# Router gates spread over two tiles' gaps, two expert units ahead of the router, scores of the second lot by sigmoid

### Which function is being tuned?

```python
# layer 0: linear attention, then a mixture of experts; each with a residual and a layernorm
x = _layernorm(x + _L0_attn_ref(x, W_qkv, W_out))
# _L0_ffn_ref (16 experts, top 2, one shared):
logits = xf @ gate_w.T
scores = sigmoid(logits)
_, topk_idx = top_k(logits + expert_bias, 2)
topk_w = take_along_axis(scores, topk_idx);  topk_w /= topk_w.sum(-1) + 1e-10
for e in range(16):
    h = silu(xf @ w1[e].T + b1[e]) * (xf @ w3[e].T + b3[e])
    y += gatew[:, e] * (h @ w2[e].T + b2[e])
y += (silu(xf @ sw1.T + sb1) * (xf @ sw3.T + sb3)) @ sw2.T + sb2
x = _layernorm(x + y)
x = _layernorm(x + _L1_attn_ref(x))   # convolution, gated scan, gelu MLP
x = _layernorm(x + _L1_ffn_ref(x))    # ternary weights
# in all: x of 8 x 1024 x 128, float32
```

### Which lines change?

Four things are moved or altered. The steps of lot 0's gates go behind the third and fourth group of the last tile but one (steps 0 to 6, and 7 to 11) and the first and second group of the last tile (12 to 18, of which 12 and 13 hold nothing, and 19 to 23); their scores on ScalarE are made one tile earlier, and their turning on TensorE stands behind the third group. In the last attention tile the normalisation of the tile before stands between the last `by_query` and its `over_keys`. On TensorE the first two expert units' products up come right behind the last `by_query`, and the router of tile NF - 2 behind them; on ScalarE the logits, the scores of lot 1 and the copy follow the second Silu. The scores of lot 1 are made with Sigmoid instead of exp, add and reciprocal.

```diff
 
 
         GATE_OPS = 24
+        FIRST_GATES = {(NF - 2, 2): (0, 7), (NF - 2, CH - 1): (7, 12), (NF - 1, 0): (12, 19), (NF - 1, 1): (19, GATE_OPS)}
         GATES_FROM, GATES_OVER = (None, 1, 58), (None, 20, 10)
 
 
...
 
                 at = slice(CH * LOTS[lot][0] * E, CH * LOTS[lot][1] * E)
                 act.wait_ge(s("logit_done"), LOTS[lot][1])
-                if lot == 2:
-                    a.activation(late_b, logits[:, at], ACT.Sigmoid).then_inc(s("scores_done"), 1)
+                ge(act, s("g_parts"), 0 if lot == 2 else lot)
+                scores = late_b if lot == 2 else g_b[:, 0:lot_chunks[lot] * E]
+                if lot:
+                    a.activation(scores, logits[:, at], ACT.Sigmoid).then_inc(s("scores_done"), 1)
                     return
-                ge(act, s("g_parts"), lot)
-                scores = g_b[:, 0:lot_chunks[lot] * E]
-                if lot == 0:
-
-                    a.activation(scores, logits[:, at], ACT.Exp, scale=-1.0).then_inc(s("score_step"), 1)
-                    act.wait_ge(s("score_step"), 1)
-                    a.activation(scores, scores, ACT.Ln, bias=one_c[:]).then_inc(s("score_step"), 1)
-                    act.wait_ge(s("score_step"), 2)
-                a.activation(scores, logits[:, at] if lot else scores, ACT.Exp, scale=-1.0).then_inc(s("scores_done"), 1)
+
+                a.activation(scores, logits[:, at], ACT.Exp, scale=-1.0).then_inc(s("score_step"), 1)
+                act.wait_ge(s("score_step"), 1)
+                a.activation(scores, scores, ACT.Ln, bias=one_c[:]).then_inc(s("score_step"), 1)
+                act.wait_ge(s("score_step"), 2)
+                a.activation(scores, scores, ACT.Exp, scale=-1.0).then_inc(s("scores_done"), 1)
 
             for t in range(NF):
                 more = t + 1 < NF
+                if t == NF - 2:
+                    gate_scores(0)
                 if t == NF - 1:
-                    gate_scores(0)
                     split_tokens(0)
                 ahead = t + 2 < NF
                 if t < NO:
...
             a.activation(two_gates(0), gate_bank(2), ACT.Copy).then_inc(s("gateT_done"), 1)
             act.wait_ge(s("gateT_ps"), 2)
             a.activation(gateT[2][0:PARTS * KP, :], gate_bank(3, 1), ACT.Copy).then_inc(s("gateT_done"), 1)
-            evac_logits(NF - 2)
-            gate_scores(1)
-            keep_x1(NF - 2)
 
 
             def high(v):
...
                     ge(act, s("up_done"), v + 1 - DEEP)
                     a.activation(silu[v % DEEP], bank[:, v % 2, :], ACT.Silu,
                                  bias=vcol("b1", u) if u < PAIRS else vcol("sb1")).then_inc(s("silu_done"), 1)
+                if v == 1:
+                    evac_logits(NF - 2)
+                    gate_scores(1)
+                    keep_x1(NF - 2)
                 if 0 < v <= UNITS * NF:
                     high(v - 1)
                 if u == LAG + 1 and t:
...
                         turn_kexp(t + 2)
                     if c == 2 and t:
                         variance(t - 1)
+                        if not more:
+                            turn_first_gates()
                     if c == CH - 1:
                         if t + 3 < NF:
                             all_keys(batch_of(t + 3))
                         if ahead:
                             queries(t + 2)
-                        if not more:
-                            turn_first_gates()
-            router(NF - 2)
 
 
             def three(to, blk, hi, lo, start, stop):
...
                     pe.wait_ge(s("t_lo_done"), t + 1)
                 if v == 0:
                     pe.wait_ge(s("prod_done"), 2 * CH * NF)
-                    pe.wait_ge(s("gateT_done"), 2)
+                if v < 2:
+                    pe.wait_ge(s("gateT_done"), v + 1)
                 ge(pe, s("silu_done"), v - 1)
                 three(bank[:, v % 2, :], GATE_B + u, t_hi[k][:], t_lo[k][:], True, True).then_inc(s("gate_ps"), 1)
                 ge(pe, s("up_done"), v - 1)
...
                 mm(part_bank(i, 1), jmat, n7_sq[:, part_at(i)], start=True, stop=True).then_inc(s("n7_var_ps"), 1)
 
             for v in range(END):
-                if v < UNITS * NF:
+                if v == 0:
+                    experts_up(0)
+                    experts_up(1)
+                    router(NF - 2)
+                elif 1 < v < UNITS * NF:
                     experts_up(v)
 
                 if v == UNITS * NF:
...
                 elif op == 6:
 
                     link(v_.scalar_tensor_tensor(lg, a_, LOW, lg, ALU.mult, ALU.add))
-                elif op == 12 and lot == 1:
-                    link(v_.tensor_scalar(b_, b_, 1.0, None, ALU.add))
-                elif op == 13 and lot == 1:
-                    link(v_.reciprocal(b_, b_))
                 elif op == 14:
                     link(v_.tensor_tensor(a_, a_, c_, ALU.add))
                 elif op == 15:
...
                     by_query(g)
                     if c == CH - 1 and foreign and more:
                         add_place(t + 1, BLOCK - WANT)
+                    if g == CH * NF - 1:
+                        normalise(t - 1)
                     over_keys(g)
                     keep_state(g)
                     if g == 0:
...
                             add_place(NO, r)
                     if foreign and more and c == 1:
                         add_place(t + 1, EARLY)
-                    if c == CH - 1 and foreign:
+                    if c == CH - 1 and foreign and more:
                         normalise(t - 1)
                     if c == CH - 1:
                         if t + 3 < NF:
                             key_max(batch_of(t + 3))
                         if t + 2 < NF:
                             query_shift(t + 2)
-                    if not more and c < CH - 1:
-                        for op in range((0, 7, 12)[c], (7, 12, GATE_OPS)[c]):
+                    if (t, c) in FIRST_GATES:
+                        for op in range(*FIRST_GATES[t, c]):
                             gate_op(0, op)
                 if t == 1:
                     mean_down_bias()
```

### What does the profiler show before the change?

One profiled execution on the slowest core, in us unless ns is written; L12 is line 12 of the kernel. 1 busy time (PEld: TensorE's weight loads), 2 busy tenths in 40 slices (PEclk: granted clock), 3 DMA queues, 4 the chain that ended last, 5 costly groups with the idle time before them and its releaser, 6 DMA issues.

```text
span 568.5 us, 6659 instructions; the slowest of 8 cores (563.7 to 568.5 us)
## 1 busy us (share of the span) xinstructions
PE 488.2 (86%) x2028; PEld 320.3 (56%) x2028; DVE 446.0 (78%) x658; ACT 256.8 (45%) x422; POOL 357.5 (63%) x328
## 2 busy tenths in 40 slices
PE   4787759897998988686999999898899979978697
PEld 3553535363645644235667777675676556656475
DVE  0789996798998988785589867986867788898733
ACT  0342513452535343123445565543455734444996
POOL 3439965999999999900456676668585636455100
PEclk8988987998999999795899999998999999999999
DMA  8610100100101001000000000000000000000001
GB/s 248 231 32 6 37 1 1 38 37 2 37 0 38 0 1 37 1 0 1 0 2 0 1 1 2 0 2 0 2 1 1 1 1 1 1 1 0 1 0 37
DMA packets 3074, 11.42 MB, mean 20 GB/s; under 512 B 416, under 2 KB 1008, under 8 KB 2784
## 3 DMA queue, kind: packets, MB, share of 16 engines
q1 hardware_dynamic: 2448, 9.84, 5.4%
q10 hardware_dynamic: 288, 0.66, 0.5%
q0 software_dynamic: 304, 0.51, 0.4%
HBM read 10.49 MB, written 0.52 MB: 19 GB/s over the span
## 4 chain that ended last, share of the span: by engine, by line
PE 35%; DVE 27%; POOL 20%; issue 10%; ACT 5%; DVEq 0%; POOLq 0%; ACTq 0%
POOL x L525 5%; PE bank L1329 5%; PE bank L1331 5%; PE bank L1330 5%; POOL x L572 4%; DVE work L1886 4%; DVE work L1895 3%; PE bank L1180 3%; POOL work L525 2%; POOL h_lo L637 2%; PE bank L1360 2%; PE bank L1090 2%; POOL single_b L525 1%; PE bank L1105 1%; PE bank L1193 1%
## 5 line engine op out<-in xcount | busy, mean ns | idle before, releaser
L637 POOL TENSOR_TENSOR h_lo<-work,h_hi 128x512 fp32r<-128x512 f32 x81 | 105.2, 1301 | 120.4 <-ACT h_hi L879 113.7
L953 ACT ACTIVATE work<-bank,vec 128x512 f32<-128x512 f32 x81 | 55.7, 687 | 84.2 <-PE bank L1331 83.9
L1886 DVE SCALAR_TENSOR_TENSOR work<-bank,vec,work 128x512 f32<-128x512 f32 x81 | 60.8, 750 | 29.7 <-ACT work L953 18.7
L1329 PE MATMUL bank<-t_hi,w_lo 128*128 128x512 f32 x162 | 79.8, 492 | 0.0
L1330 PE MATMUL bank<-t_lo,w_hi 128*128 128x512 f32 x162 | 66.0, 407 | 0.0
L1331 PE MATMUL bank<-t_hi,w_hi 128*128 128x512 f32 x162 | 65.9, 407 | 0.0
L525 POOL TENSOR_TENSOR work<-work 128x1024 f32<-128x1024 f32 x23 | 55.9, 2448 | 14.7 <-ACT work L711 9.0
L879 ACT ACTIVATE h_hi<-work 128x512 fp32r<-128x512 f32 x81 | 50.7, 626 | 28.1 <-DVE work L1895 18.6
L525 POOL TENSOR_TENSOR x<-work 128x1024 f32<-128x1024 f32 x26 | 59.4, 2286 | 1.4 <-POOL b_part L549 0.3
L1895 DVE TENSOR_TENSOR work<-work,bank 128x512 f32<-128x512 f32 x72 | 49.5, 687 | 13.7 <-PE bank L1360 9.9
L1193 PE MATMUL bank<-work,shape_c 128*128 128x512 f32 x60 | 31.8, 655 | 19.7 <-DVE work L1673 18.9
(11 more groups left out here) (326 smaller groups left out, 1128.6 us busy)
## 6 DMA issues: line engine op xcount, KB each, us to landing
xT<-in_keys_x SPq DMA_DIRECT2D x8, 512.0 KB, 3.6
x<-in_token_x SPq DMA_DIRECT2D x1, 1792.0 KB, 21.4
x<-in_w_moe SPq DMA_DIRECT2D x1, 1728.0 KB, 15.6
x<-in_token_x SPq DMA_DIRECT2D x1, 512.0 KB, 8.5
tern_w<-in_tern_w SPq DMA_DIRECT2D x1, 512.0 KB, 3.9
out<-work SPq DMA_DIRECT2D x4, 128.0 KB, 1.9
w_l<-in_w_l SPq DMA_DIRECT2D x1, 458.0 KB, 22.0
shape_c<-in_shape_c ACTq DMA_DIRECT2D x1, 384.0 KB, 11.7
```

Of the source, the lines that this page charges most:

```text
L637: pl.tensor_tensor(h_lo[v % DEEP][:], hid[v % DEEP], h_hi[v % DEEP][:].bitcast(F32), ALU.subtract).then_inc(s("h_lo_done"), 1)
L953: a.activation(silu[v % DEEP], bank[:, v % 2, :], ACT.Silu, bias=vcol("b1", u) if u < PAIRS else vcol("sb1")).then_inc(s("silu_done"), 1)
L1329: mm(to, w_lo[:, blk, :], hi, start=start, stop=False)
L1886: v_.scalar_tensor_tensor(upb[v % DEEP], bank[:, 2 + v % 2, :], vcol("b3", u) if u < PAIRS else vcol("sb3"), silu[v % DEEP], ALU.add, ALU. ...
```

### How long did it take before?

| | |
|---|---|
| time, median of 3 | 571.86 us |
| profiled execution, its own time | 571.04 us |
| its slowest core's span (cores: 563.7 to 568.5) | 568.5 us |
| PE busy | 488.2 us (86%) |
| DVE busy | 446.0 us (78%) |
| POOL busy | 357.5 us (63%) |
| ACT busy | 256.8 us (45%) |
| the chain of waits that ended last | PE 35%, DVE 27%, POOL 20%, issue 10%, ACT 5% |

### Did it help?

Faster: a run takes 0.88% less time than it did.

The changed kernel took 566.88 us (median; 564.97 to 567.77), the kernel before 571.89 us beside it: a ratio of 0.9912, with a 95% interval of 0.9883 to 0.9941. That is 5.0 us less. The spans of the eight cores, on average over the runs, went from 566.5 to 562.8 us.

A forecast was written before the change was run, and what follows sets the result against it. VectorE was taken to bound the last attention tile, TensorE the experts; -4.6 - 1.6 + 1.2 gave -5.0 us, and 3.4 us counted from the clock made it -8.4 us: 563.5 us, range 560.5 to 568.0 us.

The forecast's parts named there:

- What the gate steps took from the last tile: VectorE's row in the last attention tile: twelve wide gate steps at 0.35 to 0.39 us go, about 4.6 us less.
- What they cost in the tile before: Tile before the last: seven steps, 2.7 us, stand before a product TensorE needs; about 1.2 us comes back as waiting.
- The new order: Experts' start: begins 3.8 us earlier, less the router's 1.9 and about 0.3 us for the logits' eviction: 1.6 us net.
- The router's return: TensorE behind the second expert unit: the router's 1.9 us come back there.
- The clock: Experts' start on TensorE: clock mostly stays up once the gate-step wait goes; up to 5.4 us less, 3.4 counted.
- the prediction's sum without the clock: Last tile, tile before and experts' start together: -4.6 - 1.6 + 1.2 = -5.0 us.
- The sigmoid: Scores of lot 1: saves two more instructions, off the path.

### Why the prediction came out as it did: the direction held, two terms of its sum did not

The main cause of the 5.0 us is the new order at the experts' start: the first two expert units stand ahead of the router and no longer wait for it and for the normalisation that it needs. Put in alone (together with the sigmoid, the gate steps left in the last tile), it takes the kernel from 571.71 to 568.06 us, 3.65 of the 5.0 us. Moving the gate steps alone gives nothing: 571.75 against 571.71 us, ratio 1.0003 (0.9987 to 1.0020). On top of the new order the moved steps are worth about 1.2 us (568.06 to 566.88; two separate comparisons whose intervals overlap, so no better than a rough figure).

**What the gate steps took from the last tile: right.** The prediction took 4.6 us off VectorE's row of the last tile. The time from its first to its last query product went from 16.1 to 11.4 us, on every core.

**What they cost in the tile before: this step failed.** The prediction let the first seven steps delay TensorE by 1.2 us: 2.7 us of steps, of which VectorE's idle time takes up a part. The last tile began 5.2 us later on average (243.2 to 248.4 us), which ate the whole 4.6: its last product came 0.6 us later than before. Two things made up the difference. The sum left out the first, and allowed for the second only by counting on 3.4 of 5.4 us from the clock.

First, the steps were priced at 0.35 us each, and beside GpSimd two of them took 1.56 and 1.60 us, because GpSimd multiplies 128x1024 values in the same microseconds: all seven took 5.2 us. They stand before a product whose PSUM banks TensorE needs for the last tile, so TensorE started that tile's 12 matmuls 3.4 us later on average (236.5 to 239.9 us). With GpSimd's products cut to 16 columns and the steps left where they are, the seven took 2.7 us and TensorE started 1.2 us later than before, which is the prediction's figure.

Second, the longer wait cost clock. TensorE came to this place at half clock in both kernels: on core 0 the four matmuls just ahead took 3.78 us, and four of the same size at full clock take 1.88. Before, it went straight on with the 12 matmuls and these took 5.7 us on average; with the wait in between they took 7.5 us, and the mean clock from 232 to 247 us was 0.65 instead of 0.83. The 3.4 us and these 1.8 us are the 5.2.

The place can be mended too. With all twelve steps behind this product TensorE started the 12 matmuls when it did before (236.7 us), the last tile began 2.5 us earlier than in the changed kernel and the kernel took 564.71 us. There the steps also escape GpSimd's long products, so this run does not say by itself which of the two helped.

The Trainium skill, "SBUF — State Buffer", section "Who interferes with whom", has a rule for the first point: a VectorE instruction with two SBUF inputs contends with a GpSimd instruction that reads SBUF, and a `tensor_reduce` does not. The trace agrees: beside GpSimd's products the two `tensor_tensor` steps took 1.56 and 1.60 us, and the reduction between them its usual 0.35 us.

**The new order: right in direction, too small.** The prediction gave it 1.6 us net, 3.8 us of earlier start less the router and an eviction behind the second unit. Alone it started the first unit 3.2 us and the third 2.5 us earlier on average, and took 3.65 us off the slowest core. The router's return was smaller than its 1.9 us, since it ran at full clock on six of the eight cores (0.96 us for the same 8 matmuls), and the low clock at the experts' start ended sooner (mean 0.80 instead of 0.70 from 260 to 276 us). The mean span fell by 2.6 us, as much as the third unit gained. The other microsecond comes from the slowest core, which lay 3.0 us above the mean of the eight in the kernel before and 2.0 us in this one, averaged over the runs.

**The clock: right in place, wrong in its condition and its size.** The prediction said that the clock would mostly stay up once the wait for the gate steps was gone, and counted 3.4 us for it. At the experts' start it did: 0.96 on average instead of 0.70. But removing that wait does not do this by itself. With the gate steps alone moved, TensorE waited another 2.72 us for the normalisation ahead of the router. On five of the eight cores its matmuls then went from 0.39 to 0.63 us (on three the clock stayed at 1.00), the mean was 0.85, and the third unit began where it had (270.9 against 271.0 us). With both edits it was 0.96. What that gave can be estimated from the time between the first unit and the third: 7.5 us with the new order alone, 5.6 us with both, so 1.9 us and not 3.4. About as much, the 1.8 us above, was paid at the other end, so that on average the clock brought next to nothing on balance.

So at the third unit, averaged over the cores, the sum reads: 4.7 us off the last tile, 5.2 us back in the tile before, and 4.5 us less from the last product to the third unit (11.7 to 7.2 us) for the order and the clock together, where the prediction had 1.6 and 3.4. That is 4.0 us earlier, and the mean span fell by 3.7. The time fell by 5.0 because the slowest core also came closer to the mean (from 3.0 to 1.7 us above it), for which the prediction had no term. The measured -5.0 us is the same number as the prediction's sum without the clock (-4.6 - 1.6 + 1.2), but by coincidence: two of its three terms are not what was measured.

**The sigmoid: no effect shown.** The prediction had it off the path. Alone it measured 569.86 against 571.71 us, ratio 0.9978 with an interval from 0.9947 to 1.0008. It added one table load of 1.28 us on ScalarE and changed nothing from the last tile's first product to the third unit (27.8 us in both). Whether it is worth a few tenths or more stays open, and so does its share in the 3.65 us above. The Trainium skill, "ScalarE: Activation LUTs", section "What ACT_TABLE_LOAD costs", states about 1283 ns for the load itself; the trace's 1.28 us agrees.

### What carries over to other kernels?

Price moved VectorE steps with two SBUF inputs by what GpSimd does at the new place, not by their time at the old one: seven steps of 2.7 us took 5.2 there, and with GpSimd's products cut the delay of TensorE fell from 3.4 to 1.2 us. Look also at what stands behind the moved work: in front of a product that frees PSUM banks its length goes straight into TensorE's wait, and where TensorE comes to the wait at half clock, the clock stays down longer. Where a stage opens at half clock, look for every wait of TensorE ahead of it: removing one of two left the third unit where it was, and reordering so that ready matmuls fill the second gave most of the gain.

### What was not expected of the hardware?

- A `tensor_tensor` of 128x192 took 0.35 us, 1.56 to 1.60 us beside GpSimd's 128x1024 products, and 0.92 us beside a GpSimd `tensor_tensor` of 128x512 in the kernel with the twelve steps behind the product; the `tensor_reduce` between them always took 0.35 us.
- Cores that run the same program come to the experts at different clocks: in the kernel before, the clock from 260 to 276 us was between 0.51 and 0.83 over the eight cores and the third unit started between 268.2 and 272.7 us; in the changed kernel the clock was 0.89 to 1.00 and the third unit started between 266.3 and 267.7 us. The time is that of the slowest core, so evening this out can be a gain by itself: the mean span fell by 3.7 us and the time by 5.0.
